# The 257th key of each batch as a tensor of its own, and 256-key context pieces packed

### What is the reference?

```python
C_q  = layernorm(x) @ Wq_d                       # x: 64 x 32 x 1024
C_kv = ctx @ Wkv_d                               # ctx: 64 x 257 x 1024, Wkv_d: 1024 x 64
CqWqk  = (C_q @ W_qk).reshape(b, n, H, LKV)      # 16 heads of 64
scores = einsum('bnhl,bkl->bhnk', CqWqk, C_kv) / sqrt(64)
attn   = softmax(scores)                         # over the 257 keys
out    = einsum('bhnk,bkhd->bnhd', attn, (C_kv @ Wv_u).reshape(b, 257, H, 64))
```

### What was edited?

The keys 0 to 255 of each pair stay in the stream: a row of a piece is now 4 x 2 x 256 floats, 8192 bytes, and each piece lies in memory as one block of 1 MB. The 257th keys of all 64 contexts are one new tensor `ctxl` of 256 KB, loaded ahead of pair 0 into `KL` and projected at once with 16 products of 32 columns; ScalarE keeps the result in `CTL`. For each pair GpSimd copies one column of `CTL` into column 256 of `CT`, and the scores wait for it too. Pair 0 comes in two pieces where it came in four. The first normalisation steps of GpSimd's second block are put between these copies. Scores, softmax and all that follow keep their 257 columns.

```diff
@@ -118,7 +118,8 @@
         WVU = sb("WVU", [P, 2, H // 2 * HD])
 
         WA, WN, WSUM = sb("WA", [P, EC, NW]), sb("WN", [P, EC, NW + 1]), sb("WSUM", [P, EC // 2, NW])
-        K = sb("K", [P, SLOTS, EC, 2, NKV])
+        K = sb("K", [P, SLOTS, EC, 2, KMAIN])
+        KL, CTL = sb("KL", [P, EC, 2, PAIRS]), sb("CTL", [P, PAIRS])
         CQT = sb("CQT", [P, PAIRS, 2, NB])
         QB = sb("QB", [P, PAIRS, 2, QW])
         CT = sb("CT", [P, 2, NKV])
@@ -157,7 +158,7 @@
                     view = view.rearrange(f"p ({' '.join(names)}) -> p {' '.join(names)}", **dict(zip(names, shape)))
                 out.append(view)
                 at += n
-            assert at <= EC * 2 * NKV
+            assert at <= EC * 2 * KMAIN
             return out
         CONV, XS, SZ, DEC, GH, RS = carve((PAIRS - 4) % SLOTS, [(TOK,), (FT, TOK), (FT, TOK), (GROUPS, WAYS, NH, L), (GROUPS, WAYS, NH, L), (GROUPS, GT)])
         W, DG, GM, XT, YZ, SQ = carve((PAIRS - 3) % SLOTS, [
@@ -196,12 +197,12 @@
         MID_PS, MGT_PS = Y_PS[1]
 
         const_loaded, small_loaded, wkv_loaded = sem("const_loaded"), sem("small_loaded"), sem("wkv_loaded")
+        lasts_loaded, lasts_filled, lasts_copied, last_put = sem("lasts_loaded"), sem("lasts_filled"), sem("lasts_copied"), sem("last_put")
         x_loaded = [sem(f"x_loaded{t}") for t in range(TILES)]
         k_loaded = [[sem(f"k_loaded{s}_{n}") for n in range(PARTS)] for s in range(SLOTS)]
         piece_loaded = [sem(f"piece_loaded{n}") for n in range(PIECES)]
         query_w_loaded, value_w_loaded, down_w_loaded = sem("query_w_loaded"), sem("value_w_loaded"), sem("down_w_loaded")
         scan_w_loaded, mid_w_loaded, last_w_loaded = sem("scan_w_loaded"), sem("mid_w_loaded"), sem("last_w_loaded")
-        first_loaded = [sem(f"first_loaded{n}") for n in range(PIECES)]
 
         stats_made, mv_made, var_made, rstd_made = sem("stats_made"), sem("mv_made"), sem("var_made"), sem("rstd_made")
 
@@ -283,15 +284,20 @@
             for t in range(TILES):
                 sp.dma_start(X[:, t, :], d["x"][t]).then_inc(x_loaded[t], 16)
 
+            def context_rows(i, first, n):
+                part, at = divmod(first, EC // PARTS)
+                return d["ctx"][i][part][:, at:at + n]
+
             def load_pair(i):
 
                 wait(sp, ct_filled, i - SLOTS + 1)
 
-                pieces, loaded = (PARTS, k_loaded[i % SLOTS]) if 0 < i < PAIRS - 1 else (PIECES, piece_loaded if i else first_loaded)
+                pieces, loaded = (PARTS, k_loaded[i % SLOTS]) if i < PAIRS - 1 else (PIECES, piece_loaded)
                 n = EC // pieces
                 for piece in range(pieces):
-                    sp.dma_start(K[:, i % SLOTS, piece * n:(piece + 1) * n, :, :], d["ctx"][i][:, piece * n:(piece + 1) * n]).then_inc(loaded[piece], 16)
-
+                    sp.dma_start(K[:, i % SLOTS, piece * n:(piece + 1) * n, :, :], context_rows(i, piece * n, n)).then_inc(loaded[piece], 16)
+
+            sp.dma_start(KL[:, :, :, :], d["ctxl"]).then_inc(lasts_loaded, 16)
             load_pair(0)
             sp.dma_start(WQ[:, :, :], d["wq"]).then_inc(query_w_loaded, 16)
             sp.dma_start(WQK[:, :], d["wqk"]).then_inc(query_w_loaded, 16)
@@ -385,8 +391,19 @@
                 pool.wait_ge(gm_made, y + 1)
                 pool.tensor_tensor(GH[:, 0, :, :, :], *sizes_and_products(0), ALU.mult).then_inc(gh_made[0], 1)
 
-            rstd(1, 0)
-            base(0)
+            def put_last(i):
+
+                if i == 0:
+                    pool.wait_ge(lasts_copied, 1)
+                wait(pool, c_filled, i - 1)
+                pool.tensor_copy(CT[:, i % 2, KMAIN:NKV], CTL[:, i:i + 1]).then_inc(last_put, 1)
+
+            for i in range(PAIRS):
+                put_last(i)
+                if i == TILE_AT + 4:
+                    rstd(1, 0)
+                if i == TILE_AT + 5:
+                    base(0)
 
             n = EC // 2
             pool.wait_ge(down_w_loaded, 16)
@@ -785,7 +802,8 @@
             LN_EXP = "natural_log_exp_and_others"
             A.preload_act_table_set(LN_EXP)
             act.wait_ge(consts_made, 1)
-
+            act.wait_ge(lasts_filled, 1)
+            A.copy(CTL[:, :], CT_PS[1][:, 0:PAIRS]).then_inc(lasts_copied, 1)
 
             for half in range(2):
                 act.wait_ge(xnt_filled, half + 1)
@@ -794,7 +812,7 @@
             def copy_ct(i):
                 act.wait_ge(ct_filled, i + 1)
                 wait(act, c_filled, i - 1)
-                A.copy(CT[:, i % 2, :], CT_PS[i % 2][:, 0:NKV]).then_inc(ct_copied, 1)
+                A.copy(CT[:, i % 2, 0:KMAIN], CT_PS[i % 2][:, 0:KMAIN]).then_inc(ct_copied, 1)
 
             def numerators(i):
                 one = slice(i % 2, i % 2 + 1)
@@ -964,7 +982,7 @@
 
                 for e in range(first, end):
                     for c in range(2):
-                        last = mm(CT_PS[i % 2][c * LKV:(c + 1) * LKV, 0:NKV], WKV[:, e, :], K[:, i % SLOTS, e, c, :], start=e == 0, stop=e == EC - 1)
+                        last = mm(CT_PS[i % 2][c * LKV:(c + 1) * LKV, 0:KMAIN], WKV[:, e, :], K[:, i % SLOTS, e, c, :], start=e == 0, stop=e == EC - 1)
                 if end == EC:
                     last.then_inc(ct_filled, 1)
 
@@ -973,7 +991,7 @@
                 if part == 0:
                     wait(pe, ct_copied, i - 1)
 
-                pe.wait_ge(k_loaded[i % SLOTS][part], 16 * (i // SLOTS + (1 if i % SLOTS else 0)))
+                pe.wait_ge(k_loaded[i % SLOTS][part], 16 * (i // SLOTS + 1))
                 keys_chunks(i, part * n, (part + 1) * n)
 
             def last_keys(piece):
@@ -984,10 +1002,12 @@
             def scores(i):
 
                 pe.wait_ge(ct_copied, i + 1)
+                pe.wait_ge(last_put, i + 1)
                 wait(pe, exp_made, i - 1)
                 mm(S_PS[i % 2][:, 0:NKV], QB[:, i, :, :].rearrange("p a n -> p (a n)"), CT[:, i % 2, :], start=True, stop=True).then_inc(s_filled, 1)
 
-                wait(pe, c_copied, i)
+                if i:
+                    pe.wait_ge(c_copied, i)
                 for c in range(KC):
                     tr(C_PS[:, c * P:(c + 1) * P], CT[:, i % 2, c * P:(c + 1) * P], IDENT)
                 tr(C_PS[0:1, KMAIN:KMAIN + P], CT[:, i % 2, KMAIN:NKV], IDENT).then_inc(c_filled, 1)
@@ -1044,14 +1064,16 @@
 
 
             pe.wait_ge(wkv_loaded, 16)
-            n = EC // PIECES
-            for piece in range(PIECES):
-                pe.wait_ge(first_loaded[piece], 16)
-                keys_chunks(0, piece * n, (piece + 1) * n)
-                if piece < TILES:
-                    for half, out in enumerate((S_PS, [CTX_PS, GEN_PS])[piece]):
-                        pe.wait_ge(xn_made, 2 * piece + half + 1)
-                        transposes(out, XN, piece, half).then_inc(xnt_filled, 1)
+            pe.wait_ge(lasts_loaded, 16)
+            for e in range(EC):
+                for a in range(2):
+                    last = mm(CT_PS[1][a * LKV:(a + 1) * LKV, 0:PAIRS], WKV[:, e, :], KL[:, e, a, :], start=e == 0, stop=e == EC - 1)
+            last.then_inc(lasts_filled, 1)
+            for t in range(TILES):
+                keys_down(0, t)
+                for half, out in enumerate((S_PS, [CTX_PS, GEN_PS])[t]):
+                    pe.wait_ge(xn_made, 2 * t + half + 1)
+                    transposes(out, XN, t, half).then_inc(xnt_filled, 1)
             pe.wait_ge(xnt_copied, 4)
             pe.wait_ge(query_w_loaded, 32)
             for e in range(EC):
@@ -1350,10 +1372,12 @@
         "drow": rows(L0_attn_hy_D), "fcd": chunked(np.asarray(L0_attn_hy_fcD_w).T).reshape(P, FT * NH), "normw": np.asarray(L0_attn_hy_norm_w).reshape(FT, P).T,
         "bdown": np.asarray(L0_attn_b_down)[:, None], "dtb": rows(L0_attn_hy_dt_bias), "alog": rows(L0_attn_hy_A_log), "gate": rows(L0_attn_gate1),
     }
+    keys = ctx.reshape(PAIRS, 2, NKV, EC, P)
     shared = {
         "ident": np.eye(P, dtype=np.float32), "consts": constants(),
         "smalls": np.ascontiguousarray(np.concatenate([smalls[n] for n in SMALL], axis=1)),
-        "ctx": np.ascontiguousarray(ctx.reshape(PAIRS, 2, NKV, EC, P).transpose(0, 4, 3, 1, 2)),
+        "ctx": np.ascontiguousarray(keys[:, :, :KMAIN].transpose(0, 4, 3, 1, 2).reshape(PAIRS, P, PARTS, EC // PARTS, 2, KMAIN).transpose(0, 2, 1, 3, 4, 5)),
+        "ctxl": np.ascontiguousarray(keys[:, :, KMAIN].transpose(3, 2, 1, 0)),
         "wkv": chunked(np.asarray(L0_xattn_Wkv_d)),
         "wq": chunked(np.asarray(L0_xattn_Wq_d)),
         "wqk": np.ascontiguousarray(L0_xattn_W_qk),
```

### Where does the old version spend its time?

One profiled execution on the slowest core, in us unless ns is written; L12 is line 12 of the kernel. 1 busy time (PEld: TensorE's weight loads), 2 busy tenths in 40 slices (PEclk: granted clock), 3 DMA queues, 4 the chain that ended last, 5 costly groups with the idle time before them and its releaser, 6 DMA issues.

```text
span 300.6 us, 5526 instructions; the slowest of 8 cores (295.1 to 300.6 us)
## 1 busy us (share of the span) xinstructions
PE 262.3 (87%) x2222; PEld 173.8 (58%) x2222; DVE 128.1 (43%) x410; ACT 82.2 (27%) x210; POOL 35.3 (12%) x43
## 2 busy tenths in 40 slices
PE   0579997999899988888999699999999999199995
PEld 0348564655456555555566366656656898199561
DVE  0611442422225422222344055223434789919743
ACT  1013121231122131111121122222222268136542
POOL 6200000000000000000000003000003446803020
PEclk9999999999799999999999899999999999759999
DMA  6999999999999999999999999999997100000003
GB/s 141 308 326 329 317 334 322 333 332 327 327 333 332 327 336 323 350 326 338 332 334 335 332 337 324 337 329 332 337 260 231 43 0 2 0 0 2 0 3 140
DMA packets 13001, 75.68 MB, mean 252 GB/s; under 512 B 1712, under 2 KB 2096, under 8 KB 5296
## 3 DMA queue, kind: packets, MB, share of 16 engines
q1 hardware_dynamic: 12976, 75.32, 73.5%
HBM read 74.27 MB, written 1.05 MB: 251 GB/s over the span
## 4 chain that ended last, share of the span: by engine, by line
DMA 43%; PE 41%; DVE 9%; issue 2%; SPq 2%; ACT 1%; POOL 1%; DVEq 0%; ACTq 0%; POOLq 0%
DMA K<-ctx 38%; PE CT_PS L967 19%; DMA WQK<-wqk 5%; PE CTX_PS L1010 3%; PE S_PS L988 3%; PE PT_PS L999 1%; PE CT_PS L1058 1%; DVE K L639 1%; PE S_PS L1144 1%; PE C_PS L992 1%; DVE K L645 1%; SPq L293 1%; DVE OWT L507 1%; DVE K L612 1%; PE GEN_PS L1024 1%
## 5 line engine op out<-in xcount | busy, mean ns | idle before, releaser
L967 PE MATMUL CT_PS<-K,WKV 128*64 128x257 f32 x1024 | 129.5, 395 | 24.2 <-DMA K<-ctx 24.0
L967 PEld LDWEIGHTS CT_PS<-K,WKV 128*64 128x64 f32 x1024 | 72.2, 138 | 60.9 <-issue 23.7
L469 DVE TENSOR_REDUCE NEGMAX<-S_PS 128x1 f32<-128x257 f32 x32 | 13.6, 426 | 119.2 <-PE S_PS L988 119.2
L803 ACT ACTIVATE PR<-S_PS,NEGMAX 128x257 f32<-128x257 f32 x32 | 15.3, 477 | 93.4 <-DVE NEGMAX L469 93.4
L797 ACT COPY CT<-CT_PS 128x257 f32<-128x257 f32 x32 | 12.0, 375 | 65.0 <-PE CT_PS L967 65.0
L488 DVE COPY CTXH<-CTX_PS 64x32 f32<-64x32 f32 x128 | 24.1, 188 | 5.3 <-PE CTX_PS L1010 1.3
L988 PE MATMUL S_PS<-CT,QB 128*128 128x257 f32 x64 | 22.9, 440 | 0.5 <-issue 0.5
L1010 PE MATMUL CTX_PS<-PT,C 128*64 128x64 f32 (+1 forms) x384 | 22.8, 236 | 0.0
L1010 PEld LDWEIGHTS CTX_PS<-PT,C 128*64 128x64 f32 (+1 forms) x384 | 16.2, 134 | 9.5 <-issue 7.1
L344 POOL TENSOR_TENSOR VE<-MV,EPSC 128x1 f32<-128x1 f32 x4 | 0.9, 237 | 173.5 <-DVE MV L434 173.5
L472 DVE COPY C<-C_PS 128x384 f32<-128x384 f32 x32 | 17.6, 549 | 0.2 <-PE C_PS L993 0.2
(11 more groups left out here) (244 smaller groups left out, 289.0 us busy)
## 6 DMA issues: line engine op xcount, KB each, us to landing
K<-ctx SPq DMA_DIRECT2D x60, 1028.0 KB, 28.5
K<-ctx SPq DMA_DIRECT2D x8, 514.0 KB, 17.6
X<-x SPq DMA_DIRECT2D x2, 512.0 KB, 6.6
out<-XN SPq DMA_DIRECT2D x4, 256.0 KB, 2.1
WA<-wa SPq DMA_DIRECT2D x1, 784.0 KB, 25.4
TAPB<-taps SPq DMA_DIRECT2D x1, 616.0 KB, 7.4
WQ<-wq SPq DMA_DIRECT2D x1, 512.0 KB, 12.6
WQK<-wqk SPq DMA_DIRECT2D x1, 512.0 KB, 15.5
```

The costliest lines, as they stand in the source:

```text
L469: V.reduce_max(NEGMAX[:, i % 2:i % 2 + 1], S_PS[i % 2][:, 0:NKV], AX.X, negate=True).then_inc(max_made, 1)
L803: A.activation(PR[:, i % 2, :], S_PS[i % 2][:, 0:NKV], ACT.Exp, bias=NEGMAX[:, one], scale=1.0, accum_out=SUMS[:, one]).then_inc(exp_made, 1)
L967: last = mm(CT_PS[i % 2][c * LKV:(c + 1) * LKV, 0:NKV], WKV[:, e, :], K[:, i % SLOTS, e, c, :], start=e == 0, stop=e == EC - 1)
```

### How fast was the old version?

| | before |
|---|---|
| median of 3 runs | 302.17 us (301.27 to 310.77) |
| profiled execution: span of the slowest core, core 4 | 300.6 us |
| spans of the 8 cores in it | 295.1 to 300.6 us |
| TensorE busy | 262.3 us, 87% |
| VectorE, ScalarE, GpSimd busy | 128.1, 82.2 and 35.3 us |
| moved by the core's DMA | 75.68 MB in 13001 packets, mean 252 GB/s |
| mean granted TensorE clock, core 4 | 0.971 |

### What happened to the run time?

Change in run time: +3.2%.

The changed kernel takes 310.57 us (median of four, 310.36 to 311.08) against 302.42 us; the ratio is 1.032, with a 95% interval from 1.027 to 1.036. It is slower by 3.2%, outside the range of the prediction. The ratio is taken over fast executions and leaves out one of the kernel before, of 310.77 us, so it is not the quotient of the two medians, 1.027. Its profiled execution took 311.08 us, with a span of 309.1 us on core 1.

A forecast was written before the change was run, and what follows sets the result against it. Transfers were taken to pace the kernel for 200 us, nearly level with TensorE, which bounds it after. Saving 3.0 us of stream and 0.2 us of TensorE gave 302.4 - 3.2 = 299.0 us (302.2 - 3.2 as written), range 292.5 to 303.5.

The forecast's parts named there:

- Until about 200 us two nearly equal streams race: Until about 200 us: transfers at a share of 0.96 and 0.94, TensorE busy 38.1 and 36.9 of 40 us.
- The waits of 12.8 us bound what a faster stream gives: TensorE's waits for context pieces after the start: 12.8 of 24.0 us, the upper bound on a faster stream's gain.
- Rows of 8192 bytes stream faster by 1.5%, 3.0 us: Context transfers: rows of 8192 bytes at round addresses save an estimated 1.5% of 200 us, 3.0 us, against 8224-byte rows.
- The collision of reads at a round pitch, 309 us: Context stream: eight cores' reads collide at 8192-byte pitch, 4% slower stream, 309 us; slower by over 2% had chance 0.06.
- The column copies of GpSimd and the extra products lie off the path: GpSimd's column copy, by a like operation 0.24 us, is off the path; 16 extra small products fill idle start time.
- The first arithmetic is later by up to 0.8 us, mostly hidden, and nothing else at the start has a price: Kernel start: the 256 KB tensor ahead of pair 0 delays first arithmetic up to 0.8 us, mostly hidden by the wait.

### Why was the prediction wrong?

The forecast was 299.0 us, within 292.5 to 303.5, and 6% for slower by over 2%. The changed kernel took 310.57 us, slower by 3.2%.

**The main cause is TensorE's clock.** The granted clock fell to 0.81 at about 27 us and stayed there for some 159 us, on all eight cores of the profiled execution, on four or eight in its other three, and on two to eight when it was measured again. At it a pair of contexts takes 6.93 us of TensorE where the full clock needs 5.83 us, and where the stream needs 6.17 us (two pieces of 1.049 MB at 340 GB/s). 159 us are 22.9 pairs of 6.93 us; by 6.93 - 6.17 = 0.76 us each that is 17.4 us, an estimate from these rows. Measured inside one execution of the changed kernel, cores that lost the clock took 307.6 and 307.2 us and the others 288.2 to 289.5 us, 18 to 19 us apart.

**What in the change brings it is pair 0 in two pieces where it had four.** On one chip, with the changed kernel losing the clock on some cores in six executions of six, the kernel with only the last keys put back lost it in five of five (310.64 us) and the kernel with only the four pieces put back in one of four (296.2 us). The kernel before with the new start, and its old stream, lost it in five of five (312.32 us) beside two of seven for the kernel before. It is a matter of chance and of the chip: on another chip the kernel with halves and late last keys kept the clock in six of six. The changed kernel itself was not run on that chip. On all others together the kernels with pair 0 in halves, leaving out the one with a longer rest behind it, lost the clock in 25 of 26 executions, and those with pair 0 in four pieces in 6 of 23. So the change does not create the fall, which the kernel before has in some executions; it makes it nearly certain where it occurs at all.

Point by point:

- *Until about 200 us two nearly equal streams race.* Right before the change. After it the balance held on no core that lost the clock: TensorE was busy all the time from 40 to 230 us, and its waits for the context sank from 12.8 us to none.
- *The waits of 12.8 us bound what a faster stream gives.* The bound held. Cores that kept the clock took 288 to 292 us against 295 to 301 us before, some 6 us less.
- *Rows of 8192 bytes stream faster by 1.5%, 3.0 us.* The mechanism was right and the term too small. With 257-key rows put back, in packed pieces too, the stream ran at 331 GB/s and the cores that kept their clock took 293.8 to 296.8 us; with 8192-byte rows it ran at 339 to 340, some 2.5% more, and they took 288.2 to 289.5 us. So the term was worth some 6 us and not 3.0. The Trainium skill, in "DMA: Bandwidth & Descriptors", section "How a descriptor splits into AXI transactions", says that a transfer is split into transactions of 256 bytes, each starting at an address that is a multiple of 256, and one more for what is left at the end. A row of 8192 bytes that starts at such an address is 32 of them and one of 8224 bytes 33, by an estimate from that page 3% more, if the time goes with their number. The measured 2.5% agrees in sense and size, but no run here varied the address or the length alone.
- *The collision of reads at a round pitch, 309 us.* It did not occur. The time on that side was right for a wrong reason, since the stream got faster and not slower.
- *The column copies of GpSimd and the extra products lie off the path.* Right: the copies take 192 ns each and none shows among TensorE's waits; the extra products end within 1.9 us, while pair 0 is still on its way.
- *The first arithmetic is later by up to 0.8 us, mostly hidden, and nothing else at the start has a price.* This is the step that failed. As a delay the start was small: the query projection began 1.4 us later in the mean of the cores. But the sum passed over that pair 0 comes in two pieces, and it had no term for TensorE's clock, though the time before already held one execution of 310.77 us among three. In its place the runs showed a clock of 0.81 for 159 us, worth 18 to 19 us on each core of the changed kernel that lost it.

The first explanation of the fall was right at most in part. It held that the changed start loses the clock because TensorE no longer has a rest of some 2 us ahead of the query projection. Such a rest is not needed: with the whole old start back the kernel took 295.42 us and lost the clock in none of four executions, though six of its eight cores went into the queries with no rest. A longer one seems to be enough: with the second query weight loaded behind pair 1, and pair 0 still in halves, TensorE rested 4.1 to 6.4 us, the kernel took 293.59 us, and none of four executions lost the clock. In that kernel all eight cores were busy at the full clock in every one of the 140 us from 40 to 180 us, which refutes the other explanation, that TensorE without rests in the long stretch loses its clock.

What stays open is why halves and not quarters. In halves TensorE waits the same 0.94 us for VectorE on every core, except where the longer rest took its place, and then runs 3.72 us of query projection, so that neighbouring cores may come to it more nearly together. The five profiles in which cores lost the clock speak for that in part. Of the ten pairs of cores that lost it, nine began the query projection within 0.66 us of each other, each core by its own time; of the ten that kept it, nine lay 0.70 to 1.37 us apart. But one pair lost it 1.13 us apart, and one kept it 0.02 us apart. With halves on the chip that never lost it, pairs 0.64 and 0.66 us apart kept it, and so did pairs 0.20 and 0.22 us apart with pair 0 in four pieces. Each core's time is counted from its own first instruction, and this was not tried by itself, so it is not shown.

### What carries over to other kernels?

Price TensorE's clock beside the work: where a median of several runs holds one that is 3% off, read the spans and clocks of each core, and ask whether a change makes that case more frequent. A change to a stream and to the kernel's start should be timed apart, since here the stream's part is worth some 6 us (ratios of 0.974 to 0.986 in the kernels whose start kept the clock) and the start's part costs 18. The order in which the first tiles arrive is cheap to put back and decides more than the whole stream does.

### What did the runs show of the hardware?

- The granted clock has a level of 0.81 of the full 2.4 GHz, beside the full one and 0.50. It was taken at 26 to 28.5 us of a core's span and given back at 184.5 to 188 us, 158 to 160 us later, on each of 20 cores in five profiles, read in steps of 0.25 and 0.5 us. It was given back while TensorE was busy without a gap, and behind that the same density ran at the full clock. Three executions of 326 to 329 us held cores at a mean of 0.81 to 0.83, with spans of 318 to 327 us, more than one such fall gives (0.885 and 308 us); none of them was profiled.
- It comes on neighbouring pairs of cores and not on a whole die: in one execution cores 6 and 7 were at 0.887 and 0.886 in the mean and cores 4 and 5 of the same die at 0.979 and 0.981. The Trainium skill, in "TensorE: Matmul & The Clock Gate", part 1 on the clock gate, tells of a peak-current limiter that takes a whole die to 13/16 of the clock when three of its cores run dense matmuls, and holds it while the load lasts. The level of 0.81 agrees with 13/16; the whole die, and the hold as long as the load lasts, do not: here two cores fell alone, the clock came back while TensorE was as busy as before, and in another kernel eight cores stayed dense for 140 us at the full clock.
- The chips differ: the kernel before lost its clock in 3 of 8 executions on one, in none of 7 on another and in 2 of 7 on the third.
- Rows of 8192 bytes were read at 337 to 341 GB/s from 40 to 180 us on each core that kept its clock, with eight cores reading at once, and rows of 8224 bytes at 330 to 332, whether the pieces were packed or not.
